# Another order of two lanes' turns and other places for the dummy products in a four-layer gated attention kernel

## The edit

The order strings of all four engines and the table of dummy products are replaced. No instruction of a stage is changed. The table has 97 dummy products instead of 88.

```diff
 ORDER = {
     "tensor": (
-        "0100110000110110000100110100010100100010111011100011100101011010101011010110001100101001010101011010"
-        "1010100101010001110010011001010010011001100011111010101011100111110011001110"
+        "0001100100111010000100110101001000100001010110101101011010100110101111110010001100010101010110110101"
+        "0010100111010110010011010010001001001001101000111110101011100111110011101100"
     ),
     "vector": (
-        "11110000100010001f011000101000001111f000111f10f0f10101f1100001f10f0011ff0ff0f10f1100f010ff101f0100f1"
-        "f10f11010100010000001010100f01ff00111110110101111100110100001101f11f1011f111f1f11f000000000000001010"
-        "0111100100111111010011011101000010010110011010101111111010010100000000000000010011111110111011010101"
-        "f01010101100000111110111101011111110101"
+        "010111010001000f01101100001000ff01f01110001111010011110f0f000f0f0011ffff10f0ff1f101ff110f10f010f0ff1"
+        "f00101011101000100000f00001001011f00111110110110111100101101100011f1010111111ff11000000f101110100010"
+        "0001001111110100010101001001100110000001101101101111111010011000000000000001001110011111111111111111"
+        "00001101101011f101010101010101010101100"
     ),
     "gpsimd": (
-        "10010101fff01ffffffffffff01f010011"
+        "100101f0fff1f01fffffff0fff101f0011"
     ),
     "scalar": (
-        "000011100f01011001011001100001000010011011011110011001f101101101110000000111110101011000100100110010"
-        "110100100111001100111100110011"
+        "0001100011001100011f10101000000100100010111011011001110101111011100000001110111011010001111000001110"
+        "00100010111001100111f100111010"
     ),
 }
 
 WARM = (
-    ("0000000000", "001100000400001000", "01160", "6600000", "100000", "00300000000", "00000", "3145"),
-    ("0010001000", "103000020000000001", "30510", "1000000", "030000", "01000000000", "03620", "1063"),
+    ("0000101000", "000000010015010200", "00060", "8610030", "400000", "00000000000", "00000", "1400"),
+    ("0010000000", "101000100600010046", "50101", "3000010", "010000", "20000000000", "10403", "8000"),
 )
```

## The program it belongs to

```python
# layer l: x = x + tanh(g_xattn[l]) * attention_l(layernorm(x), ctx)
#          x = x + tanh(g_ffn[l])   * ffn_l(layernorm(x))
# l=0: cross attention, 16 heads of 64;       ffn: "flow", three cycles of small coupling networks
# l=1: attention inside blocks of 32;         ffn: mixture of 16 experts, top 4, plus a shared expert
# l=2: causal attention with rotary angles;   ffn: 8 experts weighted by a top-p rule
# l=3: sigmoid attention, 16 heads of 8;      ffn: gate/up/down with fp4 rounding of x and weights
```

## Where the time went without the edit

| | before |
|---|---|
| median of 3 runs | 207.94 us (206.94 to 208.71) |
| profiled execution, its own time | 205.74 us |
| its span on the slowest core, core 0 | 203.5 us |
| spans of the eight cores | 196.9 to 203.5 us |
| mean granted clock of the eight cores | 0.872 to 0.903 |
| TensorE busy | 176.2 us (87%), 1655 matmuls |
| VectorE busy | 116.5 us (57%) |
| ScalarE busy | 72.8 us (36%) |
| chain that ended last | TensorE 65%, VectorE 18%, issue 5%, DMA 4% |

### Its profile

How to read it: one execution, slowest core, us unless ns; L and a number is a source line. 1 busy time by engine, 2 the same in 40 slices (tenths; PEclk the granted TensorE clock), 3 DMA queues, 4 the chain that set the end, 5 groups by cost and what they waited for, 6 DMA issues and landing times.

```text
span 203.5 us, 4062 instructions; the slowest of 8 cores (196.9 to 203.5 us)
## 1 busy us (share of the span) xinstructions
PE 176.2 (87%) x1655; PEld 137.3 (67%) x1655; DVE 116.5 (57%) x374; ACT 72.8 (36%) x181; POOL 28.4 (14%) x46
## 2 busy tenths in 40 slices
PE   7679999999989898789999997999999999750363
PEld 2666789977767575769866674788999997330142
DVE  0235655447333675854676994306544664869992
ACT  2134876553542400635201600632422334350111
POOL 4100000101010011041104987001000001110000
PEclk9999999999985556955999999699999999997555
DMA  5987999500000000000000000000000000000000
GB/s 77 234 267 272 354 328 338 224 2 3 0 0 0 3 3 0 3 0 5 0 0 3 0 3 0 0 3 0 0 3 0 2 0 3 0 3 0 0 0 26
DMA packets 3043, 10.99 MB, mean 54 GB/s; under 512 B 721, under 2 KB 1873, under 8 KB 2642
## 3 DMA queue, kind: packets, MB, share of 16 engines
q1 hardware_dynamic: 3026, 10.74, 17.0%
HBM read 10.61 MB, written 0.13 MB: 53 GB/s over the span
## 4 chain that ended last, share of the span: by engine, by line
PE 65%; DVE 18%; issue 5%; DMA 4%; POOL 3%; ACT 2%; SPq 2%; POOLq 0%; DVEq 0%
PE banks L959 8%; PE banks L948 7%; PE banks L461 5%; DMA weights_sb<-in_weights 4%; PE banks L558 3%; PE banks L661 3%; PE banks L447 3%; PE banks L912 2%; PE banks L518 2%; PE banks L476 2%; PE banks L529 2%; PE banks L547 2%; PE banks L883 2%; PE banks L486 2%; DVE minus_maxima_by_quad L1056 2%
## 5 line engine op out<-in xcount | busy, mean ns | idle before, releaser
L1392 POOL TENSOR_TENSOR rstd<-mean_var,minus_half 128x1 f32<-128x1 f32 x16 | 8.9, 554 | 150.9 <-DVE mean_var L1001 150.9
L447 PE MATMUL banks<-consts_sb 128*128 128x256 bf16 x88 | 19.3, 336 | 1.1 <-ACT PT L1524 1.1
L959 PE MATMUL banks<-xnT,weights_sb 128*128 128x128 f32 x128 | 17.3, 286 | 0.0
L948 PE MATMUL banks<-weights_sb,PT 128*128 128x128 f32 x128 | 16.9, 278 | 0.0
L1266 DVE TENSOR_SCALAR PT<-banks,vectors_sb 128x128 f32<-128x128 f32 x32 | 9.7, 345 | 11.4 <-PE banks L959 11.4
L1583 ACT ACTIVATE PT<-banks,vectors_sb 128x128 f32<-128x128 f32 x32 | 9.8, 365 | 18.2 <-PE banks L959 18.2
L959 PEld LDWEIGHTS banks<-xnT,weights_sb 128*128 128x128 f32 x128 | 16.1, 201 | 0.2 <-issue 0.2
L948 PEld LDWEIGHTS banks<-weights_sb,PT 128*128 128x128 f32 x128 | 15.3, 191 | 1.1 <-issue 0.8
L447 PEld LDWEIGHTS banks<-consts_sb 128*128 128x128 bf16 x88 | 10.0, 119 | 6.0 <-ACT PT L1524 1.9
L1441 ACT ACTIVATE xnT<-banks 128x128 f32<-128x128 f32 x14 | 3.9, 276 | 20.3 <-PE banks L467 20.2
L1469 ACT ACTIVATE P<-banks,minus_maxima 128x128 f32<-128x128 f32 x32 | 8.9, 381 | 3.1 <-DVE minus_maxima L1049 3.1
(11 more groups left out here) (292 smaller groups left out, 391.3 us busy)
## 6 DMA issues: line engine op xcount, KB each, us to landing
weights_sb<-in_weights SPq DMA_DIRECT2D x1, 2372.0 KB, 24.3
weights_sb<-in_weights SPq DMA_DIRECT2D x1, 2304.0 KB, 29.1
weights_sb<-in_weights SPq DMA_DIRECT2D x4, 512.0 KB, 8.7
weights_sb<-in_weights SPq DMA_DIRECT2D x1, 1546.0 KB, 15.5
setup_weights<-in_setup_w SPq DMA_DIRECT2D x1, 960.0 KB, 17.4
consts_sb<-in_consts SPq DMA_DIRECT2D x1, 520.0 KB, 10.2
weights_sb<-in_weights SPq DMA_DIRECT2D x1, 161.0 KB, 9.6
ctxT<-in_ctxT SPq DMA_DIRECT2D x2, 64.0 KB, 3.3
```

The source lines that it names most:

```text
L447: mm(bank.t[:, 0:WARM_COLS], ident16, cst16[:, 0:WARM_COLS], start=True, stop=True)
L948: last = mm(bank.t[:, 0:P], G.PT[:, (e % 2) * 8 + c, :], W("w2_2")[:, at:at + P], start=c == 0, stop=c == CHUNKS2 - 1)
L959: last = mm(bank.t[:, half * P:(half + 1) * P], W("w1_2")[:, at:at + P], G.xnT[:, 0, :], start=True, stop=True)
L1392: pool.tensor_tensor(G.rstd[:, :], G.mean_var[:, :, 1], minus_half[:, :], ALU.pow).then_inc(*G.from_pool.up())
```

## Forecast, written ahead of the run

TensorE was taken to bound the kernel up to about 174 us, VectorE's fp4 rounding the end from about 182 us. 207.9 - 4 (clock) + 2.0 (dummies) - 1.0 (tail) = 204.9 us, between 199.5 and 211.

## Timing with the edit

Slower: a run takes 2.4% more time than it did.

The time is 211.47 us (median of 7 runs) against 207.94 us; the ratio of the undisturbed runs is 1.0245, with a 95% interval of 1.016 to 1.033. The kernel became slower by 2.45%, and the prediction of 204.9 us (199.5 to 211) missed. The profiled execution took 210.62 us, with spans of 196.8 to 208.5 us on the eight cores (203.5 us at most before). The page counts 96 dummy products; the table of the change holds 96 as well, and the 97 that stands ahead of the prediction and in it is a miscount by one (so 8 more, not nine). Some executions of every kernel are disturbed, with one or both dies longer at the lower clock; all ratios leave these out, and where an experiment was profiled in one (four of six) its clock figures are those of the die that ran faster, unless all eight cores are named.

A forecast was written before the change was run, and what follows sets the result against it.

The forecast's parts named there:

- The dummies moved ahead of the first fall: Flow stage, before the clock falls at 60 us: recover 8 us of elapsed time at 0.50, saving 4 us.
- The price of the dummies: On TensorE: nine more dummy products at 0.22 us each cost at most 2.0 us, as some stand in waits.
- the sum's silence on the stretch from 100 to 140 us: 207.9 - 4 + 2.0 - 1.0 = 204.9 us, with no term for the clock from 100 to 140 us.
- The alternation of both lanes' wide rounding: Tail, VectorE: wide operations alternating between lanes start every 0.60 us instead of 0.73, saving 1.0 us.
- the other side: Flow's 16 added dummies don't hold the clock, TensorE waits on new turns: about 3.5 us more, 211 us; slower: chance 0.23.

## Afterwards

### Why the prediction was wrong

The main cause: the new order of turns lets TensorE's clock fall to 1.2 GHz in turned attention. Averaged over the cores, 14.3 us between 100 and 140 us are spent there at a granted clock of 0.50, before 3.7 us. A microsecond at 0.50 costs half a microsecond, so that is 5.3 us, and the change lost 5.4 us in the mean core behind about 100 us, after it had been 2.4 us ahead. With the old order put back from turned attention on, and the new dummies kept, the ratio to the kernel before was 1.0085 instead of 1.0245; with 23 dummy products added in turned attention and the order left as it is, it was 0.993.

- The dummies moved ahead of the first fall were to win back 8 us of the time at half clock and so save 4 us. This step held: from 40 to 100 us the time at 0.50 went from 23.6 to 12.5 us, 11.1 us less, worth 5.5. The dummies did it: with them alone, in the old order, it was 11.0 us, and with the new order and the old dummies 30.9.
- The price of the dummies was mis-sized. I counted the net growth of the table (nine, in fact 8), at 2.0 us at most. But 25 more stand ahead of the second lane's expansion of the routing weights in the mixture of experts, at which the two kernels were compared, because those taken out were mostly in the last stages. A run of three dummies takes 0.22 us longer than one in the timeline, 0.11 us each, so 25 cost 2.8 us at full clock. Up to that point the time at 0.50 is 12.4 us less, which should give 6.2 us; 2.4 were left. The dummies account for 2.8 at most, and the other 1.0 I did not follow up.
- The step that failed is the sum's silence on the stretch from 100 to 140 us. I read the clock of the kernel before only up to 100 us, and gave the new order one term, -1.0 us in the tail. The order has a term in the clock, and it is the largest loss: the new order with the old dummies took 221.7 us, 5.9% more than the kernel before. The dummies of the change give 3.5 of these 5.9 points back. Order and dummies cannot be priced apart: the same dummies in the old order gave a ratio of 1.015 (0.999 to 1.032), which shows no gain.
- The alternation of both lanes' wide rounding was to save 1.0 us. The spacing came as forecast, 0.60 us an operation instead of 0.73, but the end did not come closer: from the second lane's last attention residual to the last residual of all are 20.6 us before (180.46 to 201.07) and 20.8 us after (184.81 to 205.62). The second lane goes through its first rounding alone, and the wide work starts later behind it: its fused scale and product is issued 8.3 us behind that residual (193.08), the first lane's 6.1 us (190.91), where before the first lane's had come 2.7 us behind it (183.15) and filled the same time.
- For the other side the prediction gave 211 us, which is near the 211.5 measured, but by another mechanism, so that nearness is luck: there the first fall stayed and TensorE waited for results. In fact the first fall shrank, a second one came, and TensorE was busy for 39.03 of the 40 us from 100 to 140 us on the slowest core.

Taken together, the change does not spend more time at the lower clock over the whole span (43.8 us in the mean core, before 46.2). It gained 6.2 us by the clock early and paid 3.8 for them; then it lost 4.9 us up to the end of sigmoid attention, where the clock is worth 5.3, and 0.5 behind it, which makes 3.0 us in the mean core. So with the late fall reduced to 5.4 to 7.9 us at 0.50 the kernel comes back to about the time of before (ratios of 0.993 with the 23 dummies added, 1.0085 with the old late order, 1.0015 with old late order and dummies) and not to the forecast 204.9 us.

What is not settled: why the old late order behind the new early part has 5.4 to 7.9 us at 0.50 from 100 to 140 us where the kernel before has 3.7, and which turn of the new late order is the one that matters. No run separates the turns of one engine from those of another. The late order behind the old early part has no time: joined at the turn behind the mixture of experts, these strings leave the engines waiting for each other without end. The new order with the old dummies, the new dummies in the old order, and the changed kernel with the old late dummies rest on two undisturbed runs each.

### What to carry to other kernels

When a change reorders work on TensorE, read the granted clock of every core and over the whole span, since a fall that is removed at one place can come back at another. Two stages of short, narrow products that ran side by side were such a place in this kernel, and a few full-width dummy products in them can be worth more than they cost: 23 of them (2.5 us) turned a ratio of 1.0245 into 0.993 here. Dummies ahead of a fall have their price too: the early ones gave 6.2 us of clock, of which 2.4 were left. A table of dummies belongs to its order: the same table was worth 3.5 points under one order and nothing that could be measured under the other.

### What the runs showed of the hardware

The granted clock fell while TensorE was almost never idle. In the changed kernel it fell on core 6 inside products of 32 and of 4 rows that followed each other closely, after a wait of 0.82 us, and on core 4 it stayed at 1.00 through the same instructions, after a wait of 0.83 us. The Trainium skill's page "TensorE: Matmul & The Clock Gate", section "What's actually happening", ties the clock to how busy TensorE has been lately; the busy share of the profile did not show it here (39.03 of 40 us at a clock of 0.74), while 23 products that use all 128 rows, put between the narrow ones, raised the clock of that stretch to 0.96 to 1.00 on the four cores of one die and to 0.87 on the other's, from 0.74 on the slowest core. Whether it was their rows or only that there were more of them, no run separates. I had not expected either.

The time of the kernel is that of its slowest core, and cores of one execution that run the same program differ by how long they are at the lower clock: 196.8 to 208.5 us after the change. The best cores of both kernels are equal (196.9 and 196.8 us); what the change made worse is how long most cores are at the lower clock between 100 and 140 us: 3.2 to 7.2 us before, 3.2 to 20.8 us after, five of the eight over 13 us.
